# Router and experts of a four-stage kernel moved into the block of the first stages, with rows normalised earlier and turns, gathers, loads and the odd rows' sum reordered

## What was changed

The second block is gone: what each engine did in it is now appended to what it does in the first, with the code moved whole. Beyond that:

- rows 0 to 7 are normalised in VectorE's attention loop, before it takes out attention's last sum; rows 8 to 15 follow the loop;
- TensorE turns ten tiles before the first half of the logits, then three, then turns those logits, then three more (it was 12, logits, 4, turned logits);
- the shared expert's parts come in the same order for each group, its sum buffer `sh` has four places instead of two, and TensorE does `shared_two(2, 0)` ahead of turning the half lists;
- the weights of pair 2 are loaded after four tiles of X are in `out`, those of pair 4 right behind (when the shared expert has read its inputs), instead of after tiles 7 and 8;
- GpSimd issues gathers 0 and 1 ahead of adding tiles 8 and 9 into X, and 2 and 3 ahead of tiles 10 and 11;
- of `odd_sum`, the last 512 rows are loaded on chip, VectorE adds them to the shared expert's last products, and two DMAs of 512 KB accumulate that into `out`; before, one DMA added those rows in HBM and four of 256 KB followed.

```diff
 # vector, in the attention loop of stage 3
+                def row(i):
+                    if i % 4 == 0:
+                        dve.wait_ge(rstd3_ready, i // 4 + 1)
+                    if i >= 8:
+                        dve.wait_ge(xn_stored[i // 2 % 4], XN0 + 16)
+                        dve.wait_ge(xn_turned, i - 7)
+                    dve.tensor_scalar(xnb[:, i % 8, :], X[:, i, :], mv[:, i, 0:1], rstd[:, i:i + 1],
+                                      ALU.subtract, ALU.mult).then_inc(xn_ready, 1)
+
                 for s in range(STEPS4 + 8):
                     i, c = s // CH, s % CH
+                    if s == STEPS4 + 6:
+                        dve.wait_ge(p_turned, 2 * STEPS4)
+                        dve.wait_ge(spare_stored, 64)
+                        for n in range(8):
+                            row(n)
...
+                for i in range(8, NT):
+                    row(i)
 # block
-        with nc.Block() as block:
-            @block.sync
...
 # tensor
-                turn_four(0)
-                turn_four(1)
-                turn_four(2)
+                turn_rows_x(0, 10)
                 pe.wait_ge(bias_in, 32)
                 logits(0)
-                turn_four(3)
+                turn_rows_x(10, 13)
                 turn_logits(0)
+                turn_rows_x(13, NT)
                 logits(1)
                 turn_logits(1)
...
                 shared_up(0, 1)
-                shared_up(1, 1)
-                turn_keys()
                 shared_up(1, 0)
+                turn_keys()
+                shared_up(1, 1)
...
-                turn_halves()
                 shared_two(2, 0)
+                turn_halves()
                 pe.wait_ge(iota2_set, 2)
                 turn_around()
                 shared_two(2, 1)
 # scalar
-                        need(act, acc_ready, i - 1)
-                        act.activation(sh[:, n % 2, :], bank((4, 5, 2, 3)[n]), ACT.Copy, scale=tgate[:, 3:4]).then_inc(sh_ready, 1)
+                        need(act, acc_ready, i - 3)
+                        act.activation(sh[:, n, :], bank((4, 5, 2, 3)[n]), ACT.Copy, scale=tgate[:, 3:4]).then_inc(sh_ready, 1)
 # sync
-                    if i == 7:
+                    if i == 3:
                         sp.wait_ge(acc_stored[0], 64)
                         load_pair(sp, 2)
-                    if i == 8:
                         sp.wait_ge(sgu_done, 2 * (GCH - 1))
                         load_pair(sp, 4)
...
                 for t in range(5, PAIRS):
                     load_pair(sp, t, gu6_done, y6_done)
+                sp.wait_ge(gu6_done, 2 * (PAIRS // PW * PW) + 2)
+                sp.wait_ge(added[1], 16 * PAIRS)
+                sp.dma_start(odd_l, odd_sum[NS * P:T, :].rearrange("(n p) d -> p n d", p=P)).then_inc(odd_in, 16)
 # gpsimd
-                into_x(NS - 4)
-                into_x(NS - 3)
                 pool.wait_ge(idx_ready, 1)
...
                 gather(0)
                 gather(1)
+                into_x(NS - 4)
+                into_x(NS - 3)
+                gather(2)
+                gather(3)
                 into_x(NS - 2)
                 into_x(NS - 1)
-                for e in range(2, GR):
+                for e in range(4, GR):
                     gather(e)
...
-                pool.dma_start(out[NS * P:T, :], odd_sum[NS * P:T, :], accum_op=ALU.add, max_dma_last_dim=4 * 4 * D).then_inc(merged_l, 16)
                 pool.dma_start(out[0:NS * P, :], odd_sum[0:NS * P, :], accum_op=ALU.add, max_dma_last_dim=4 * 4 * D).then_inc(merged, 16)
-                pool.wait_ge(merged_l, 16)
-                for n in range(KD):
-                    pool.wait_ge(sh_ready, NS + n + 1)
-                    pool.dma_start(out_v[:, NS + n, :], sh_l[:, n, :], accum_op=ALU.add).then_inc(shared_added, 16)
+                for n in range(0, KD, 2):
+                    pool.wait_ge(sh_ready, NS + n + 2)
+                    pool.dma_start(out_v[:, NS + n:NS + n + 2, :], odd_l[:, n:n + 2, :], accum_op=ALU.add).then_inc(shared_added, 16)
 # vector, last; scalar's four copies into sh_l are gone
+                dve.wait_ge(odd_in, 16)
+                for n in range(KD):
+                    dve.wait_ge(sd_done, NS + n + 1)
+                    dve.scalar_tensor_tensor(out=odd_l[:, n, :], in0=bank((2, 3, 4, 5)[n]), scalar=tgate[:, 3:4], in1=odd_l[:, n, :],
+                                             op0=ALU.mult, op1=ALU.add).then_inc(sh_ready, 1)
```

More of the change, by code:

```diff
@@ new lines, in build @@
+        list_ready, list_turned, idx_ready, iota2_set = sem("list_ready"), sem("list_turned"), sem("idx_ready"), sem("iota2_set")
+        sgu_done, ssil_ready, ub_ready, hs_ready, sd_done, sh_ready, acc_ready = (
+            sem(n) for n in ("sgu_done", "ssil_ready", "ub_ready", "hs_ready", "sd_done", "sh_ready", "acc_ready"))
+        acc_stored = [sem(f"acc_stored{r}") for r in range(3)]
+        BIG = 1e30
+        NE = NT * E1
+        SEC = E1 + 2
+        GEC = GROUPS + TOPG
+        used[0] = 0
@@ new lines, in build @@
+        ub = arena(SW)
+        sh = arena(KD * D).rearrange("p (n d) -> p n d", n=KD)
+        hs = [ct_flat[:, 2 * T + NE:2 * T + NE + SW], ct_flat[:, 3 * T + NE:3 * T + NE + SW]]
+        flip = arena(CAP)
+        rsum = arena(NT)
+        keyc = arena(NT)
+        keyi = arena(NT, I32)
+        rowi = arena(1, I32)
+        rowf = arena(1)
+        assert used[0] <= KEPT
+        keys = xnb.rearrange("p r d -> p (r d)")[:, 0:T // 2]
+        sc_b = ct_flat[:, 0:NE].rearrange("p (i e) -> p i e", e=E1)
@@ new lines, in build, with up_count, rest_of @@
+        emp = ct_flat[0:CAP, T + 3 * E1:T + 5 * E1].rearrange("p (n e) -> p n e", n=2)
+        XG = xnt_flat.rearrange("p (g k s) -> p g k s", g=B, k=KD)
+        out_v = out[0:T, :].rearrange("(i p) d -> p i d", p=P)
+        rows_v = rows[0:T, :].rearrange("(i p) d -> p i d", p=P)
+        GCH = T // D
+        NS = NT - KD
+        def up_count(g, m):
+            return 2 * g + m + 1
+        TURN = (0, 1, 4, 5)
+        def rest_of(a):
+            return a[:, D:SW].rearrange("p (q c) -> p q c", q=2)
@@ new lines, in tiles_of @@
+        def tiles_of(a, odd):
+            return a.rearrange("p (q two c) -> p q two c", q=2, two=2)[:, :, odd, :]
+        GR, OR, PAIRS = 8, 6, E1 // 2
+        g_in6 = [sem(f"gathered{r}") for r in range(GR)]
+        added = [sem("even_added"), sem("odd_added")]
+        row_turned, bt_out, gu6_done, sil6_ready, h6_ready, h6_turned, ht6_out, y6_done, o_ready, merged = (
+            sem(n) for n in ("row_turned", "bt_out", "gu6_done", "sil6_ready", "h6_ready", "h6_turned", "ht6_out", "y6_done",
+                             "o_ready", "merged"))
@@ new lines, in shared_product, with into_x @@
+                def shared_product(g):
+                    for m in range(2):
+                        pool.wait_ge(ssil_ready, up_count(g, m))
+                        pool.wait_ge(ub_ready, up_count(g, m))
+                        need(pool, sd_done, g * 4 - 4)
+                        cols = (slice(0, D), slice(D, SW))[m]
+                        pool.tensor_tensor(hs[g % 2][:, cols], ssil[:, cols], ub[:, cols], ALU.mult).then_inc(hs_ready, 1)
+                def into_x(i):
+                    pool.wait_ge(sh_ready, i + 1)
+                    pool.tensor_tensor(X[:, i, :], X[:, i, :], sh[:, i % KD, :], ALU.add).then_inc(acc_ready, 1)
@@ new lines, in _, with gather @@
+                shared_product(0)
+                for g in range(GCH - 2):
+                    shared_product(g + 1)
+                    for i in range(4 * g, 4 * g + 4):
+                        into_x(i)
+                def gather(e):
+                    need(pool, row_turned, e - GR + 1)
+                    need(pool, h6_ready, e - GR + 1)
+                    pool.indirect_dma_start(xg[0:CAP, e % GR, :], None, rows,
+                                            bass.IndirectOffsetOnAxis(ap=idx[0:CAP, e:e + 1], axis=0)).then_inc(g_in6[e % GR], 16)
@@ new lines, in add @@
+                def add(e):
+                    need(pool, added[e % 2], e // 2 * 16)
+                    pool.wait_ge(o_ready, e + 1)
+                    pool.indirect_dma_start((out, odd_sum)[e % 2], bass.IndirectOffsetOnAxis(ap=idx[0:CAP, e:e + 1], axis=0),
+                                            ob[0:CAP, e % OR, :], None, compute_op=ALU.add).then_inc(added[e % 2], 16)
+                pool.wait_ge(idx_ready, 1)
+                pool.wait_ge(rw_stored, 16)
+                for r in range(4):
+                    pool.wait_ge(xn_stored[r], XN0 + 16 * NT // 8)
@@ new lines, in _ @@
+                gather(0)
+                gather(1)
+                into_x(NS - 4)
+                into_x(NS - 3)
+                gather(2)
+                gather(3)
+                into_x(NS - 2)
+                into_x(NS - 1)
+                for e in range(4, GR):
+                    gather(e)
+                for r in range(3):
```

(183 more changed lines are left out.)

600 lines of the change are left out of this document (173 added, 427 removed).

## The computation

```python
x = x + tanh(g_xattn[0]) * token_experts(layernorm(x), token_ids, ctx, ctx, ctx)       # stage 1
x = x + tanh(g_ffn[0])   * mx_quantised_ffn(layernorm(x), w_gate, w_up, w_down)        # stage 2
x = x + tanh(g_xattn[1]) * attention(layernorm(x), ctx, ctx, gamma)                    # stage 3, 8 heads
x = x + tanh(g_ffn[1])   * moe(layernorm(x), gate_w, bias, w_gate, w_up, w_down, ws_gate, ws_up, ws_down)

def moe(h, ...):                                    # E=64, K=6, H=512, F=192
    topk_w, topk_ids = grouped_topk(h @ gate_w, bias)      # 8 groups, the best 4, then the best 6 experts
    y = 0
    for e in range(E):                              # up to CAP rows of tokens for each expert
        y[tokens_of(e)] += weight * (silu(h_e @ w_gate[e]) * (h_e @ w_up[e])) @ w_down[e]
    shared = silu(h @ ws_gate) * (h @ ws_up) @ ws_down
    return y + shared
```

## The kernel as it stood

| what | value |
|---|---|
| time, median of 3 runs | 1073.44 us (1073.34 to 1076.33) |
| time of the profiled execution | 1077.39 us |
| its span | 1075.6 us |
| PE busy | 962.3 us (89%) |
| DVE busy | 657.7 us (61%) |
| POOL busy | 639.4 us (59%) |
| ACT busy | 400.4 us (37%) |
| last attention product on PE ends | 639.03 us |
| VectorE's choice of experts and lists | 655.54 to 711.6 us |
| `idx` is written | 719.90 us |
| loads of expert weights for pairs 2, 4 and 3 are issued | from 710.98 us |
| pairs of experts follow each other, in steps of | 9.36 us |
| last load of weights is issued; the DMA rate falls | 980.07 us; after 1000 us |
| last accumulating DMA is issued (two, 1.72 us) | 1054.56 us |

### One profiled run, no edit

The page is one execution under the profiler, slowest core; times in us unless marked ns, Lnnn a source line. Parts: engine busy times, 40 slices in busy tenths (PEclk is TensorE's granted clock), DMA queues, the critical chain, the costliest instruction groups (busy, mean ns, idle before and its releaser), DMA issues. The chain is left out here.

```text
span 1075.6 us, 13598 instructions
## 1 busy us (share of the span) xinstructions
PE 962.3 (89%) x4376; PEld 471.0 (44%) x4398; DVE 657.7 (61%) x1204; ACT 400.4 (37%) x805; POOL 639.4 (59%) x565
## 2 busy tenths in 40 slices
PE   5879999669999999799999998958999999999981
PEld 4445544324444444344444444314555555555530
DVE  6679888968888887677777777951222222222220
ACT  4334544334444444566666654221111111111110
POOL 4496887558888886786777650252445554444431
PEclk9989999879999999999999999988999999999996
DMA  7654555340000001500004204158999999999548
GB/s 256 233 137 118 128 118 137 55 131 2 1 1 1 1 2 40 191 25 20 21 20 155 100 33 163 59 196 307 337 335 338 332 339 339 337 341 337 132 64 175
DMA packets 63796, 162.90 MB, mean 151 GB/s; under 512 B 9920, under 2 KB 10064, under 8 KB 63152
## 3 DMA queue, kind: packets, MB, share of 16 engines
q1 hardware_dynamic: 46960, 115.89, 30.9%
q0 software_dynamic: 16640, 41.95, 18.0%
q10 hardware_dynamic: 128, 4.19, 1.1%
HBM read 129.67 MB, written 40.72 MB: 158 GB/s over the span
## 5 line engine op out<-in xcount | busy, mean ns | idle before, releaser
L579 POOL TENSOR_TENSOR ARENA<-ARENA 128x512 f32<-128x512 f32 x128 | 133.4, 1063 | 54.2 <-DVE ARENA L822 54.1
L1418 POOL DMA_INDIRECT out<-ARENA,idx x32 | 46.0, 1437 | 133.8 <-DVE ARENA L1571 129.0
L1005 PE MATMUL PS<-SLAB,ARENA 128*128 128x512 bf16 x497 | 116.5, 382 | 8.3 <-DVE ARENA L773 5.1
L1829 ACT ACTIVATE ARENA<-PS 96x192 f32<-96x192 f32 x64 | 20.9, 327 | 228.2 <-PE PS L1707 143.1
L1571 DVE COPY ARENA<-PS 96x512 f32<-96x512 f32 x64 | 41.1, 681 | 94.6 <-PE PS L1726 94.6
L1226 ACT ACTIVATE ARENA<-PS,ARENA 128x512 f32<-128x512 f32 x128 | 86.9, 683 | 23.6 <-DVE ARENA L816 20.3
L1707 PE MATMUL PS<-SLAB,ARENA 128*96 128x384 f32 x240 | 82.9, 499 | 0.0
L816 DVE TENSOR_REDUCE ARENA<-PS 128x2 f32<-128x1024 f32 x64 | 78.2, 1222 | 6.9 <-PE PS L1039 6.5
L1005 PEld LDWEIGHTS PS<-SLAB,ARENA 128*128 128x128 bf16 x512 | 48.9, 98 | 68.1 <-issue 13.6
L1050 PEld LDWEIGHTS PS<-ident,ARENA 128*128 128x128 f32 x512 | 54.8, 141 | 51.1 <-issue 35.0
L1192 ACT ACTIVATE ARENA<-PS 128x512 f32<-128x512 f32 x64 | 38.2, 597 | 103.2 <-PE PS L1005 84.6
(11 more groups left out here) (265 smaller groups left out, 1845.4 us busy)
## 6 DMA issues: line engine op xcount, KB each, us to landing
SLAB<-in_L_ffn_w_gate SPq DMA_DIRECT2D x30, 384.0 KB
SLAB<-in_L_ffn_w_up SPq DMA_DIRECT2D x30, 384.0 KB
X<-in_L_ffn_w_down SPq DMA_DIRECT2D x14, 768.0 KB
SLAB<-in_L_ffn_w_down SPq DMA_DIRECT2D x10, 768.0 KB
CT<-in_L_ffn_w_gate SPq DMA_DIRECT2D x16, 384.0 KB
CT<-in_L_ffn_w_up SPq DMA_DIRECT2D x16, 384.0 KB
X<-in_ctx SPq DMA_DIRECT2D x4, 1024.0 KB, 5.4
XNT<-in_L_ffn_w_gate SPq DMA_DIRECT2D x16, 256.0 KB
```

The lines of the kernel that those rows point to most:

```text
L579: last = pool.tensor_tensor(prob[s % 4][:, h, :], prob[s % 4][:, h, :], rec[:, s % 4, h:h + 1].to_broadcast([P, D]), ALU.mult)
L1005: last = pe.matmul(bank(b), QT[:, par, k * P:(k + 1) * P], w[:, k, c * D:(c + 1) * D], start=(k == 0), stop=(k == KD - 1))
```

## On the chip

The kernel now needs 1.7% less time.

The changed kernel takes 1056.15 us (median of 4 runs, 1054.44 to 1057.53) against 1074.09 us before (4 runs, 1073.34 to 1076.33). The ratio is 0.9829, with a 95% interval of 0.9807 to 0.985: 17.9 us less. The forecast was 1055 us. The execution that was profiled has a span of 1055.6 us, 20.0 us less than the profiled one of before.

The account below looks back on a forecast made before the run. Three serial stretches were taken to set the end: attention to the choice of experts, finished lists to the first expert, and the DMA tail. 4 + 4 + 5 + 1 + 4 = 18 us off gave 1055 us, range 1049 to 1063.

Parts of the forecast that it names:

- Earlier logits: From attention to the choice of experts: eight rows ready early and ten turns first start the logits near 645, 4 us off.
- TensorE's clock: At the wait for the first gather, spent at clock 0.50: a shorter wait gives back about 1 us.
- The shared expert's products out of the list's way: Between the half lists' turn and the turning around: shared products done earlier no longer hold it up, 4 us off.
- The gathers free of weight loads: At the first gather: pairs 2 and 4 load some 18 us earlier, so it lands in about 4 us, 5 us off.
- The weight loads keep up: During the expert pairs: loads ran some 20 us ahead of need and start earlier too, so they hold nothing up.
- The tail: After the last issue: one MB fewer in accumulating transfers saves 5 us, its on-chip load takes back about 1, 4 us off.
- The forecast way to a slower kernel: Early rows delay attention's last sum by 4 us, gathers queue, odd rows' load holds the tail: about 1077 us; slower 0.02.

## Afterwards

### Why the prediction was right

The forecast was 1055 us from 1073.4, with 18 us off; the kernel takes 1056.15 us, 17.9 us off 1074.09 (ratio 0.9829, 0.9807 to 0.985). The main cause is the way from the choice of experts to the first expert: 12.1 of the 20.1 us that the two traces differ by lie between the choice's start and the shared expert's last up products (379.09 us before, 366.95 after), and all but 0.4 us of that is gone when TensorE turns the first gathered rows ("the stretch" below is this way from the choice's start to the last up products). Three things that ran beside this way were moved off it: 4 us of the shared expert's products, 2 us of GpSimd's sums, and weight loads that made the first gather wait 5.5 us longer. Starting the logits earlier is worth 4.7 us, the shorter DMA tail 3.3 us.

That the number came so close is in part luck. One term of the sum did not come (the clock, 1 us), a gain of 1.9 us was not in it (GpSimd's sums), and the two profiled executions differ by 20 us where the medians differ by 17.9. The terms one by one:

- Earlier logits, put at 4 us from normalising eight rows beside attention's last products and turning ten tiles instead of twelve first: right. From attention's last products to the choice it is 16.36 us instead of 21.06. With the eight rows put back behind the loop it is 19.72 us. About 1.2 us of that 3.36 is TensorE's clock: behind a wait of 2.27 us for the rows it was 0.50 in the next 3 us, and ten turns took 6.41 us instead of 5.38. With late rows at full clock it was 18.51 us, in a kernel that kept the joined block and the new turns and had the rows, the products' and GpSimd's order, the loads and the tail as before. So 2.15 us come from the early rows and 2.55 from what that kernel kept: by its trace 0.4 before the first turn of rows, 1.3 from turning ten tiles instead of twelve ahead of the logits, 0.85 behind the second turns.
- The shared expert's products out of the list's way, put at 4 us: right. The turn and the turning around were 4.73 us apart and are 0.79. With that order alone put back, the list came 4.69 us later and the stretch grew by 5.0 us, the products running at clock 0.51.
- What was not in the sum: 1.9 us from GpSimd. From the turning around to the list's end it was 3.52 us and is 1.61. Before, GpSimd added tiles 8 and 9 into X just as VectorE computed the list's last values, and two of VectorE's operations on 96x64 took 1.18 and 1.17 us instead of 0.19 and 0.28. Moving those sums behind the first gathers freed them. With the sums put back as well as the products, two operations took 1.19 and 1.30 us and the list came 2.15 us later than with the products alone. The times fit one instruction waiting out the other: in that kernel the first stretched operation ends at 713.70 us, the first of GpSimd's two sums near 713.64 (712.39 plus half of 2.49). The Trainium skill, SBUF — State Buffer, "Who interferes with whom", has it that VectorE and GpSimd share a pair of ports as an exclusive lock, and that where a VectorE instruction uses that pair too, whoever issues first has it for the whole instruction and the other is blocked. The trace agrees. The timeline of the kernel before at this place:

```profile
717.25 2.54 POOL L1399 TENSOR_TENSOR X<-X,ARENA 128x512 f32<-128x512 f32 x2 [6.67 <-ACT ARENA L1801]
717.38 1.18 DVE L1548 TENSOR_SCALAR CT<-CT 96x64 f32<-96x64 f32 x1
...
718.49 0.18 DVE L1549 TENSOR_SCALAR CT<-CT 96x64 f32<-96x64 f32 x1
...
718.70 1.17 DVE L1550 SCALAR_TENSOR_TENSOR CT<-CT,ARENA 96x64 f32<-96x64 f32 x1
...
719.90 0.19 DVE L1552 CAST idx<-CT 96x64 int32<-96x64 f32 x1
```

- The gathers free of weight loads, put at 5 us: the mechanism was right. From the issue of the first gather to TensorE's first use it was 9.04 us and is 3.49. Two kernels that differ in that stretch only in when pairs 2 and 4 are loaded had 3.45 us (loads long done) and 8.49 us (loads around the gather, DMA engines 0.95 busy), and 4.1 us between them in the stretch. But the changed kernel with only these loads put back late was no slower: its ratio is 0.9831 against 0.9829. The gather then took 6.96 us and the stretch grew by 1.3 us, as the first expert products ran faster (3.71 us instead of 5.12). So what the loads cost depends on the order around them: in the changed kernel their early place is worth 1.3 us of this stretch by the traces and nothing that the times show. Gathers and loads are issued by different engines, and the gather is delayed all the same. The Trainium skill, DMA: Bandwidth & Descriptors, "Issuing engines are not separate DMA queues", has it that all issuers' transfers run on the same 16 engines and interleave; the trace agrees.
- TensorE's clock, put at 1 us given back because the wait is shorter: wrong, this is the step that failed. The wait fell from 9.83 to 2.40 us, but the granted clock is still 0.62 over the first 9 us of expert work (0.63 before), and the first eight expert products took 5.12 us, against 4.66 before and 2.75 at full clock. So up to 0.5 us was lost there, not 1 us gained. In the other kernels that were run the same products took 3.71 to 5.32 us. A window and a row of the timeline of the kernel before:

```profile
729.00:738.00 9.00, 7.84 (x24) 4.48 (x25) 0.41 (x1) 1.80 (x4) 2.77 (x3) 0.63 0.79 271
```

```profile
731.78 4.66 PE L1707 MATMUL PS<-SLAB,ARENA 128*96 128x384 f32 x8
```

- The weight loads keep up: right. The experts' pairs follow each other in 9.36 us before and after, although they start 16.7 us earlier.
- The tail, put at 4 us for one MB fewer in accumulating transfers: right in mechanism, a little too large. From the shared expert's last up products to the end it is 37.72 us instead of 40.97, 3.3 us less. With the old tail alone put back it is 41.16. The forecast had the DMA engines work for 19 us after the last issue; they work for some 15 of these, and their share is 0.00 from 1072 us to the end at 1075.6.

The forecast way to a slower kernel had the eight early rows delay attention's last sum and all behind it. The sum was delayed, from 639.07 to 640.99 us, but that cost about 0.2 us: the first eight tiles do not wait for it, and the turn of the ninth waits 0.23 us for its rows, at 643.20 us; the ten turns took 5.38 us, against 5.20 where all were ready. The gathers did not queue behind loads (3.49 us from issue to use), and the load of the odd rows held up nothing: it was issued at 1025.48 us and landed in 5.3 us, and VectorE's sum over it at 1033.92 waited for TensorE's products.

### What to carry to other kernels

When a chain of small steps hands over to a stage that streams, list what each engine and the DMA engines do in the last 10 us of that chain. Products, sums and prefetches that could run at another time are paid for there: here 4 us of products, 2 us of a neighbour's sums and up to 4 us of weight loads, and all three were moved, none removed. Load what the next stage needs well ahead of the first small gather, as here; loading it all behind the gathers was not tried.

### What the runs showed of the hardware

A short VectorE operation beside a GpSimd sum of 128x512 took 1.17 to 1.30 us instead of 0.19 to 0.28, about the length of that sum (1.25 us each). Not every operation beside it was stretched: in the kernel before, one of 0.18 us between the two long ones was not.

TensorE's granted clock was lost to short waits. After 2.27 us the next 3 us stood at 0.50 in one kernel, and in another, with the same 2.27 us of waiting at nearly the same place, the next 3 us stood at 1.00. What decides between them was not settled; ten turns took 6.41 us in the one and 5.20 us in the other.
